# Cross-attention with one PSUM buffer for the scores, the sum of exponentials in PSUM, and another order of work behind the key tiles

## The chip, the core and the metric

The kernel runs on one core of a Trainium2 chip. TensorE (PE in the rows, its weight loads PEld), VectorE (DVE), ScalarE (ACT), GpSimd (POOL) and SyncE (SP, which issues DMAs) each work through a program of their own, in order, and meet only at semaphores. The metric is device time in microseconds (us) from the first to the last instruction of a run.

## What is computed

A layer of gated cross-attention and then a mixture of experts, in float32. What the change touches is the attention: 8 batches of 512 latents, 1024 context rows, 16 heads of 64.

```python
q = (lat @ Wq).reshape(b, n, HEADS, DHEAD).transpose(0, 2, 1, 3)
kv = ctx @ Wkv
k, v = jnp.split(kv, 2, axis=-1)
...
k = apply_rope(k, cos[None, None], sin[None, None])
scale = DHEAD ** (-0.5)
attn = jnp.einsum('bhnd,bhsd->bhns', q, k) * scale
attn = jnp.clip(attn, -11.0, 11.0)
attn = jax.nn.softmax(attn, axis=-1)
out = jnp.einsum('bhns,bhsd->bhnd', attn, v)
out = out.transpose(0, 2, 1, 3).reshape(b, n, INNER)
return out @ Wo + bo
```

## The kernel before

The attention goes through 64 **pairs** of heads, numbered g = 8b + p (batch b, pair p of the batch; m = p mod 4). One pass of the loop is eight **steps** c = 0 to 7, one for each tile of 128 keys, and three pairs are in work at once. In the pass of g, step c

- makes the scores of key tile c of pair g-1 (`scores`, two heads by 512 queries, in one of two PSUM buffers chosen by `c % 2`); ACT takes their exponential into `e[:, c % 4]`, POOL clips it in place to the exponentials of the bounds, and DVE adds it up over the tiles in `e_sum`;
- weighs the values with the exponentials, two steps behind (`ps_o`);
- projects pair g: keys in two halves (`ps_k`, c = 0 and 4), queries (`ps_k` again, c = 2), and for four pairs together the values of one key tile (`ps_v`, c = 3, 5, 6, 7 of m = 0 and c = 1, 3, 5, 7 of m = 1);
- finishes pair g-2: the sums over the keys by a matmul with ones ("den" below, into `ps_y`), their reciprocal on ACT and DVE (`r_den`), the normalised output on POOL (`o_n`), its product with `Wo` in two halves (`ps_y`, c = 5 and 7), and the addition to the rows (DVE `add_result`).

Everything is split into a rounded part and a rest ("hi" and "lo") for the float32r matmuls, so a projection or a score tile is six matmuls. Turning the keys by the rotary table takes all engines: ACT swaps the 32-row quarters of `ps_k` into `k_sw` (four copies), DVE multiplies `ps_k` by the cosine and `k_sw` by the sine (which frees `ps_k`, semaphore `s_cos`), POOL adds, ACT writes the hi part of `k_t` and DVE the lo part (`s_khi`, `s_klo`). The queries stay in `ps_k` until ACT has written the hi part of `q_t` and DVE the lo part (`s_qlo`). So `ps_k` passes from half 0 of the keys to the queries to half 1 of the keys, and each projection waits until DVE has let go of the one before.

Within a step each engine's order is the order of the `if` blocks in its own `step` function; nothing reorders it. From the second batch on, pieces of the router for the batch before (`route`, DVE, with some work on PE in step 4 of p = 2, 3, 4 and 6), the layer norms of the batch after (`prepare`), and its transposes (`turn_rows`, `place_rows`, p = 7 and the first step of p = 0) are put into the same steps.

Of the kernel before, what the change touches and what calls it, by code (L numbers as in the profile page):

```python
# [11 lines left out]
P = 128  # L12
# [694 lines left out]
def attention(nc, pers, rope, ins, wqk_dram, wv_dram, xs_dram, slots_dram, gates_dram, router):  # L707


    with ExitStack() as ctx:  # L710
# [30 lines left out]
        scores = ctx.enter_context(nc.psum_tensor("scores", [P, 2, CH], F32))  # L741
# [25 lines left out]
        OUT = {5: 0, 7: 1}  # L767
# [25 lines left out]
        def value_tile(m, c):  # L793

            if m == 0:
                return {3: 0, 5: 1, 6: 2, 7: 3}.get(c)
            if m == 1:
                return {1: 4, 3: 5, 5: 6, 7: 7}.get(c)
            return None
# [78 lines left out]
        def _(pe):  # L878
# [10 lines left out]

            def step(g, m, c, project, attend, b=None, p=None):  # L890
# [3 lines left out]
                if attend:  # L894
                    pe.wait_ge(s_exp, 1 + g * 8 + c)
                    if c == 0:
                        pe.wait_ge(s_qlo, 1 + g)
                        pe.wait_ge(s_klo, 1 + g * 2)
                    if c == 4:
                        pe.wait_ge(s_klo, 2 + g * 2)  # L900
                    for part, (kp, qp) in enumerate(((0, 0), (0, 1), (1, 0))):
                        for hh in range(2):
                            rows = slice(hh * DH, (hh + 1) * DH)
                            mm = pe.matmul(scores[:, c % 2, hh * N:(hh + 1) * N], k_t[rows, att, kp, c * P:(c + 1) * P],  # L904
                                           q_t[rows, att, qp, :], start=(part == 0), stop=(part == 2))
                    mm.then_inc(s_scores, 1)
# [12 lines left out]
                tile = value_tile(m, c) if project else None  # L919
                if tile is not None:  # L920
                    quad = g // 4
                    if tile == 0:
                        pe.wait_ge(wv_loaded, quad * 16 + 16)
                    if tile == 0 and p == 0:
                        pe.wait_ge(s_affine, 1 + (b + 1) * CHUNKS)
                    pe.wait_ge(s_v, 1 + quad * 8 + tile)
                    k = 0
                    for cc in range(C2):
                        for a, bb in ((0, 0), (0, 1), (1, 0)):
                            mm = pe.matmul(ps_v[:], ctx_t[:, a, cc, tile * P:(tile + 1) * P], wv[:, bb, cc],  # L930
                                           start=(k == 0), stop=(k == 5))
                            k += 1
                    mm.then_inc(s_vp, 1)

                if project and c in (0, 4):
                    half = c // 4
                    if c == 0:
                        pe.wait_ge(w_loaded[jj], (g - jj) // 2 * 16 + 16)
                    else:
                        pe.wait_ge(s_qlo, 2 + g)  # L940
                    pe.wait_ge(s_cos, 1 + g * 2 + half)
                    k = 0
                    for cc in range(C2):
                        for a, bb in ((0, 0), (0, 1), (1, 0)):
                            mm = pe.matmul(ps_k[:], wqk[:, jj, bb, cc, 1], ctx_t[:, a, cc, half * N:(half + 1) * N],  # L945
                                           start=(k == 0), stop=(k == 5))
                            k += 1
                    mm.then_inc(s_k, 1)

                if project and c == 2:  # L950
                    pe.wait_ge(s_cos, 2 + g * 2)
                    k = 0
                    for cc in range(C2):
# [983 lines left out]
```

## Time and profile before

| | us |
|---|---|
| median of 3 runs (lowest, highest) | 2500.61 (2500.23, 2509.32) |
| span of the profiled execution | 2497.7 |
| in it: first query projection to last, 63 passes of the loop | 1790.4 |
| busy in the span: PE / DVE / POOL / ACT | 2279.6 / 2022.6 / 1733.2 / 1541.5 |

The span is from the first to the last instruction of one profiled execution; it lies 2.9 us under the median of the runs. Busy time is no proof that an engine is the bound: matmuls are pipelined, and a row of a matmul overlaps the next one's. Where the rows say x6, that many instructions of a kind were merged, and the time in front is the start of the first.

### The profile page before, as it was taken

The numbers are of one execution on the slowest core, as the hardware profiler recorded it, in microseconds if no ns is written. First come the engines' busy times: TensorE is split into PE (matmuls) and PEld (weight loads), VectorE is DVE, ScalarE is ACT, GpSimd is POOL, SyncE is SP. The second block draws the span as 40 slices with busy tenths as digits, with TensorE's granted clock in tenths as the row PEclk, the third lists the DMA queues.
The fourth block names the chain that finished last, engine by engine and source line by source line (L and its number), as shares of the span: only waits on it lengthen the run. The fifth ranks groups of instructions, "written<-read, shape, count | busy, mean of one in ns | idle before, by whom it ended". The sixth has DMA issues, their size and how long they took to land. (4 is left out here: it accounts for less than half of the span.)

```text
span 2497.7 us, 40655 instructions
## 1 busy us (share of the span) xinstructions
PE 2279.6 (91%) x11366; PEld 1272.1 (51%) x11366; DVE 2022.6 (81%) x3507; ACT 1541.5 (62%) x2620; POOL 1733.2 (69%) x1515
## 2 busy tenths in 40 slices
PE   3999999999999999999999999999997989999990
PEld 2444445444444444454444444444443668987770
DVE  4778787988988898888889888988896757788883
ACT  4667666756676666667666766665662337766660
POOL 2777685588868886877798688868874700277776
PEclk9999999999999999999999999999998999999995
DMA  9533443111211111111111121111114447799994
GB/s 343 192 127 123 144 154 123 39 62 47 73 48 60 43 60 62 64 60 52 58 47 60 46 74 47 60 48 62 51 52 158 160 150 259 262 327 316 331 321 131
DMA packets 163057, 305.76 MB, mean 122 GB/s; under 512 B 19763, under 2 KB 99059, under 8 KB 160115
## 3 DMA queue, kind: packets, MB, share of 16 engines
q1 hardware_dynamic: 134706, 235.40, 27.6%
q0 software_dynamic: 24576, 67.14, 8.2%
q8 instruction: 105, 1.72, 0.3%
q14 instruction: 150, 1.22, 0.2%
q10 hardware_dynamic: 3520, 0.27, 0.1%
HBM read 172.99 MB, written 129.76 MB: 121 GB/s over the span
## 5 line engine op out<-in xcount | busy, mean ns | idle before, releaser
L1140 POOL TENSOR_SCALAR e<-e 128x1024 f32<-128x1024 f32 x512 | 707.7, 1382 | 319.2 <-ACT e L1048 265.9
L1048 ACT ACTIVATE e<-scores 128x1024 f32<-128x1024 f32 x512 | 525.0, 1025 | 425.9 <-PE scores L904 382.2
L1288 DVE TENSOR_TENSOR e_sum<-e_sum,e 128x1024 f32<-128x1024 f32 x384 | 590.6, 1538 | 100.6 <-POOL e L1140 100.3
L969 PE MATMUL ps_o<-e,v 128*64 128x512 f32 x2048 | 558.8, 624 | 7.9 <-POOL e L1140 7.9
L904 PE MATMUL scores<-q_t,k_t 64*128 64x512 f32 x3072 | 503.7, 433 | 15.5 <-issue 9.7
L904 PEld LDWEIGHTS scores<-q_t,k_t 64*128 64x128 f32 x3072 | 253.2, 188 | 376.4 <-issue 288.2
L1883 POOL DMA_INDIRECT more<-results_in_blocks,index x256 | 246.7, 964 | 247.3 <-DMA results_in_blocks<-more 165.5
L1066 ACT ACTIVATE k_sw<-ps_k 32x512 f32<-32x512 f32 x512 | 301.7, 589 | 53.9 <-PE ps_k L945 48.5
L1120 POOL DMA_INDIRECT rows_in_blocks<-room,r_index_now x192 | 257.4, 1340 | 48.9 <-issue 47.9
L1132 POOL TENSOR_TENSOR k_c<-k_c,k_sw 128x512 f32<-128x512 f32 x128 | 192.6, 1505 | 46.7 <-DVE k_sw L1273 43.9
L945 PE MATMUL ps_k<-ctx_t,wqk 128*128 128x512 f32 x768 | 215.2, 416 | 1.0 <-DVE ctx_t L1164 0.3
L930 PE MATMUL ps_v<-wv,ctx_t 128*128 128x512 f32 x768 | 212.7, 412 | 2.4 <-ACT v L1059 2.4
L969 PEld LDWEIGHTS ps_o<-e,v 128*64 128x64 f32 x2048 | 102.1, 135 | 190.5 <-issue 157.5
L1800 PE MATMUL ps_out<-down_all,room 128*128 (+1 forms) x640 | 194.0, 385 | 2.3 <-DVE room L1858 1.4
L930 PEld LDWEIGHTS ps_v<-wv,ctx_t 128*128 128x128 f32 x768 | 134.8, 188 | 72.2 <-issue 45.5
L945 PEld LDWEIGHTS ps_k<-ctx_t,wqk 128*128 128x128 f32 x768 | 137.3, 192 | 65.9 <-issue 39.2
L1825 DVE SCALAR_TENSOR_TENSOR x<-more,gate,x 128x256 f32<-128x256 f32 x256 | 123.1, 481 | 50.7 <-DMA more<-results_in_blocks,index 49.5
L1780 PE MATMUL ps_hid<-x_nat,room 128*128 128x128 f32 x1024 | 157.4, 276 | 1.3 <-DVE room L1854 1.2
L1005 PE MATMUL ps_y<-wo,o_n 128*128 128x256 f32 x512 | 148.3, 413 | 11.2 <-DVE x L1211 7.6
L1278 DVE TENSOR_TENSOR k_t<-k_c,k_t 128x512 fp32r<-128x512 f32 x128 | 122.6, 958 | 42.8 <-ACT k_t L1074 42.7
L1005 PEld LDWEIGHTS ps_y<-wo,o_n 128*128 128x128 f32 x512 | 89.3, 195 | 127.7 <-issue 110.3
L1757 ACT ACTIVATE x_nat<-ps_x 128x256 f32<-128x256 f32 x320 | 121.2, 379 | 49.3 <-PE ps_x L1807 45.3
(286 smaller groups left out, 3498.6 us busy)
## 6 DMA issues: line engine op xcount, KB each, us to landing
rows_in_blocks<-room SPq DMA_DIRECT2D x16, 2560.0 KB, 10.7
x_nat<-rows_in_blocks SPq DMA_DIRECT2D x160, 256.0 KB, 5.1
results_in_blocks<-more SPq DMA_DIRECT2D x80, 512.0 KB, 4.1
wqk<-wqk_pairs SPq DMA_DIRECT2D x65, 512.0 KB, 3.5
wv<-wv_quads SPq DMA_DIRECT2D x17, 1024.0 KB, 4.8
x_nat<-in_ctx SPq DMA_DIRECT2D x9, 1024.0 KB, 7.8
wo<-in_L_xattn_Wo SPq DMA_DIRECT2D x66, 128.0 KB, 3.3
down_all<-in_L_ffn_down_w SPq DMA_DIRECT2D x16, 512.0 KB, 6.1
```

The lines of the kernel that those rows point to most:

```text
L904: mm = pe.matmul(scores[:, c % 2, hh * N:(hh + 1) * N], k_t[rows, att, kp, c * P:(c + 1) * P], q_t[rows, att, qp, :], start=(part == 0), s ...
L930: mm = pe.matmul(ps_v[:], ctx_t[:, a, cc, tile * P:(tile + 1) * P], wv[:, bb, cc], start=(k == 0), stop=(k == 5))
L945: mm = pe.matmul(ps_k[:], wqk[:, jj, bb, cc, 1], ctx_t[:, a, cc, half * N:(half + 1) * N], start=(k == 0), stop=(k == 5))
L969: mm = pe.matmul(ps_o[hh * DH:(hh + 1) * DH, :], v[:, tile, buf, hh * DH:(hh + 1) * DH], e[:, tile % 4, hh * N:(hh + 1) * N], start=(tile ...
L1005: mm = pe.matmul(ps_y[:, i, :], o_n[:, t * P:(t + 1) * P], wo[:, jj], start=True, stop=True)
L1048: act.activation(e[:, c % 4], scores[:, c % 2], ACT.Exp, scale=SCALE).then_inc(s_exp, 1)
L1066: st = act.activation(k_sw[to], ps_k[of], ACT.Copy)
L1120: pool.indirect_dma_start(xs_dram, bass.IndirectOffsetOnAxis(ap=router.index_now[:, t, k:k + 1], axis=0), router.rows[:, t], None).then_in ...
L1140: pool.tensor_scalar(e[:, c % 4], e[:, c % 4], EXP_HI, EXP_LO, ALU.min, ALU.max).then_inc(s_clip, 1)
L1288: dve.tensor_tensor(total, e[:, 0] if c == 2 else total, e[:, tile % 4], ALU.add).then_inc(s_sum, 1)
L1800: pe.matmul(ps_y[:, i % 4, 0:D], act_g[:, i % 4], w, start=True, stop=True).then_inc(s_dn, 1)
L1883: pool.indirect_dma_start(land[:, k], None, y_dram[0:blocks_of(b, k) * P, :], bass.IndirectOffsetOnAxis(ap=at, axis=0)).then_inc(y_in[k], 16)
```

## The change

The two score buffers become one, and the two PSUM banks set free hold `e_acc`, in which DVE now adds the exponentials; only the last addition of a pair (step 0 of the next pass) writes `e_sum` in SBUF. With one buffer, the scores of a tile wait for the exponential of the tile before (`2 + g * 8 + c` in place of `1 + ...`).

PE's order in a step changes. Behind the scores of an even step stand the projections, and the product with `Wo` (half 0 in step 6, half 1 in step 0 of the next pass). Behind the scores of an odd step stand the value products of two key tiles, and den in step 1. Value projections move to the end of their steps (steps 4, 6, 7 of m = 0, steps 0, 2, 4, 6 of m = 1, step 0 of m = 2).

The other engines follow. ACT takes the exponential first in every step, then the rest; the swaps of a key half are spread over two or three steps, the exponential that gives the seed of the reciprocal and the hi part of the queries go to step 3, and the hi part of the second key half to step 0 of the next pass. On DVE the multiplications by cosine and sine go from steps 1 and 5 to steps 2 and 7, behind the addition of that step, the reciprocal to step 3, the lo part of the queries to step 4, both behind the addition of their step, the lo parts of the keys to steps 5 and 1, `add_result` to steps 7 and 1. On POOL the clip comes first in every step, and the rest moves by a step.

```diff
-        scores = ctx.enter_context(nc.psum_tensor("scores", [P, 2, CH], F32))
+        scores = ctx.enter_context(nc.psum_tensor("scores", [P, CH], F32))
+        e_acc = ctx.enter_context(nc.psum_tensor("e_acc", [P, CH], F32))
...
+            return {(0, 4): 0, (0, 6): 1, (0, 7): 2, (1, 0): 3, (1, 2): 4, (1, 4): 5, (1, 6): 6, (2, 0): 7}.get((m, c))
...
+            def score_tile(g, att, c):
+                pe.wait_ge(s_exp, 2 + g * 8 + c)
...
+            def project_keys(g, jj, half):
+                if half == 0:
+                    pe.wait_ge(w_loaded[jj], (g - jj) // 2 * 16 + 16)
+                else:
+                    pe.wait_ge(s_qlo, 2 + g)
+                pe.wait_ge(s_cos, 1 + g * 2 + half)
...
+            def project_queries(g, jj):
+                pe.wait_ge(s_cos, 2 + g * 2)
...
+            def weighted_values(g, m, c):
+                pe.wait_ge(s_clip, 1 + g * 8 + c)
...
+                for tile in ((c + 5) % 8, (c + 6) % 8):
+                    for hh in range(2):
+                        mm = pe.matmul(ps_o[hh * DH:(hh + 1) * DH, :], v[:, tile, buf, hh * DH:(hh + 1) * DH],
+                                       e[:, tile % 4, hh * N:(hh + 1) * N], start=(tile == 0), stop=(tile == 7))
...
+                if c == 0 and exists(g - 3):
+                    pe.wait_ge(s_on, 2 + (g - 1) * 2 + 2)
+                    pe.wait_ge(s_add, 2 + (g - 1) * 2 + 1)
...
+            SWAP = {0: (0, 0, 1), 1: (0, 2, 3), 4: (1, 0), 5: (1, 1, 2), 6: (1, 3)}
...
+                if c == 3 and tail:
+                    act.wait_ge(s_log, g + 1)
+                    act.activation(r_den[:], r_den[:], ACT.Exp, scale=-1.0).then_inc(s_seed, 1)
+                if project and c == 3:
+                    act.wait_ge(s_q, g + 1)
+                    act.activation(q_t[:, jj, 0], ps_k[:], ACT.Copy).then_inc(s_qe, 1)
...
+                if (attend and c >= 2) or (tail and c == 0):
+                    tile = (c + 7) % 8
+                    dve.wait_ge(s_clip, 2 + g * 8 + c)
...
+                    dve.tensor_tensor(e_sum[:] if c == 0 else e_acc[:], e[:, 0] if c == 2 else e_acc[:], e[:, tile % 4],
+                                      ALU.add).then_inc(s_sum, 1)
+                if project and c in (2, 7):
...
+                if c == 7 and tail:
+                    add_result(g, 0)
+                if c == 3 and tail:
                     dve.wait_ge(s_seed, g + 1)
...
-                if project and c == 2:
+                if project and c == 4:
                     dve.wait_ge(s_qe, g + 1)
```

**DVE, steps 2 to 4 of one pass.** Before, from the multiplication by the cosine of the first key half (step 1) to the lo part of that half (step 4):

```order
L1272 TENSOR_TENSOR k_c<-ps_k,cos_t 128x512 [waits s_klo,s_swapped]
L1273 TENSOR_TENSOR k_sw<-k_sw,sin_t 128x512
L1288 TENSOR_TENSOR e_sum<-e 128x1024 [waits s_den,s_clip]
L1291 TENSOR_TENSOR o_n<-ps_y,r_den 128x512 [waits s_seed]
L1293 SCALAR_TENSOR_TENSOR r_den<-o_n,r_den 128x512 [waits s_part]
L1297 TENSOR_TENSOR q_t<-ps_k,q_t 128x512 [waits s_qe]
L1288 TENSOR_TENSOR e_sum<-e_sum,e 128x1024 [waits s_sum,s_clip]
L1278 TENSOR_TENSOR k_t<-k_c,k_t 128x512 [waits s_khi]
```

The same instructions in the changed kernel, where the first row is the first addition of the pair:

```order
L1307 TENSOR_TENSOR e_acc<-e 128x1024 [waits s_sum,s_clip]
L1314 TENSOR_TENSOR k_c<-ps_k,cos_t 128x512 [waits s_klo,s_swapped]
L1315 TENSOR_TENSOR k_sw<-k_sw,sin_t 128x512
L1307 TENSOR_TENSOR e_acc<-e_acc,e 128x1024 [waits s_sum,s_clip]
L1320 TENSOR_TENSOR o_n<-ps_y,r_den 128x512 [waits s_seed]
L1322 SCALAR_TENSOR_TENSOR r_den<-o_n,r_den 128x512 [waits s_part]
L1307 TENSOR_TENSOR e_acc<-e_acc,e 128x1024 [waits s_sum,s_clip]
L1326 TENSOR_TENSOR q_t<-ps_k,q_t 128x512 [waits s_qe]
L1299 TENSOR_TENSOR k_t<-k_c,k_t 128x512 [waits s_khi]
```

The cosine now stands behind the first addition instead of ahead of it, and between the reciprocal and the lo part of the queries stands the addition of tile 3.

**PE, from the queries to the second key half.** Before, in a pass without value projections (L904 scores, L955 queries, L969 value products, L945 keys):

```order
L955 MATMUL ps_k<-lat_t,wqk 128x512 [waits s_cos]
L955 MATMUL ps_k<-lat_t,wqk 128x512 x5
L969 MATMUL ps_o<-e,v 64x512 [waits s_oraw,s_clip]
L969 MATMUL ps_o<-e,v 64x512
L904 MATMUL scores<-q_t,k_t 128x512 [waits s_exp]
L904 MATMUL scores<-q_t,k_t 128x512 x5
L969 MATMUL ps_o<-e,v 64x512 [waits s_clip]
L969 MATMUL ps_o<-e,v 64x512
L904 MATMUL scores<-q_t,k_t 128x512 [waits s_klo,s_exp]
L904 MATMUL scores<-q_t,k_t 128x512 x5
L945 MATMUL ps_k<-ctx_t,wqk 128x512 [waits s_cos,s_qlo]
```

And in the changed kernel (L896 scores, L919 queries, L948 value products, L909 keys):

```order
L919 MATMUL ps_k<-lat_t,wqk 128x512 [waits s_cos]
L919 MATMUL ps_k<-lat_t,wqk 128x512 x5
L896 MATMUL scores<-q_t,k_t 128x512 [waits s_exp]
L896 MATMUL scores<-q_t,k_t 128x512 x5
L948 MATMUL ps_o<-e,v 64x512 [waits s_oraw,s_clip]
L948 MATMUL ps_o<-e,v 64x512 x3
L896 MATMUL scores<-q_t,k_t 128x512 [waits s_klo,s_exp]
L896 MATMUL scores<-q_t,k_t 128x512 x5
L909 MATMUL ps_k<-ctx_t,wqk 128x512 [waits s_cos,s_qlo]
```

The value products of tiles 0 and 1 stand in one block behind the scores of step 3; the wait of the second key half for `s_qlo` is the same as before.

## Rows read from the trace of the kernel before

**Rows 1.** Windows, batch 4, query projection to query projection: length, PE, PEld, DVE, ACT, POOL busy; PE clock, DMA.

```profile
946.39:977.34 30.95, 30.95 (x142) 15.51 (x141) 27.77 (x53) 19.86 (x29) 18.88 (x16) 1.00 0.19 62
...
1005.09:1035.43 30.34, 26.16 (x117) 11.59 (x115) 25.06 (x39) 16.60 (x23) 27.42 (x27) 0.89 0.13 44
...
1147.11:1178.66 31.55, 27.64 (x136) 13.75 (x134) 27.57 (x32) 24.06 (x34) 18.99 (x15) 0.95 0.13 40
sum 232.27, PE 222.28 PEld 107.87 DVE 200.65 ACT 151.71 POOL 183.94; mean PE 27.79 PEld 13.48 DVE 25.08 ACT 18.96 POOL 22.99
```

**Rows 2.** Timeline, PE in the passes p = 4 and 5: start, length, line, operation.

```profile
1090.47 1.08 PE L969 MATMUL ps_o<-e,v 128*64 128x512 f32 x4
1091.38 1.03 PE L977 MATMUL ps_y<-e_sum,ones_dh 128*64 128x512 f32 x4
1092.34 0.96 PE L904 MATMUL scores<-q_t,k_t 64*128 64x512 f32 x6
1093.23 1.65 PE L955 MATMUL ps_k<-lat_t,wqk 128*128 128x512 f32 x6
1094.82 1.08 PE L969 MATMUL ps_o<-e,v 128*64 128x512 f32 x4
1095.83 0.96 PE L904 MATMUL scores<-q_t,k_t 64*128 64x512 f32 x6
...
1106.32 1.13 PE L1005 MATMUL ps_y<-wo,o_n 128*128 128x256 f32 x4
```

**Rows 3.** Timeline, steps 1 to 4 of p = 3, all engines.

```profile
1033.25 1.03 ACT L1048 ACTIVATE e<-scores 128x1024 f32<-128x1024 f32 x1
...
1034.48 1.04 POOL L1140 TENSOR_SCALAR e<-e 128x1024 f32<-128x1024 f32 x1
...
1034.53 0.96 PE L904 MATMUL scores<-q_t,k_t 64*128 64x512 f32 x6
...
1035.62 1.03 ACT L1048 ACTIVATE e<-scores 128x1024 f32<-128x1024 f32 x1 [0.36 <-PE scores L904]
...
1035.98 1.21 DVE L1288 TENSOR_TENSOR e_sum<-e 128x1024 f32<-128x1024 f32 x1
1036.54 0.62 ACT L1051 ACTIVATE r_den<-r_den 128x512 f32<-128x512 f32 x1
...
1037.19 0.69 DVE L1291 TENSOR_TENSOR o_n<-ps_y,r_den 128x512 f32<-128x512 f32 x1
...
1037.92 0.69 DVE L1293 SCALAR_TENSOR_TENSOR r_den<-o_n,r_den 128x512 f32<-128x512 f32 x1
...
1038.53 0.68 DVE L1297 TENSOR_TENSOR q_t<-ps_k,q_t 128x512 fp32r<-128x512 f32 x1
...
1040.82 1.66 PE L945 MATMUL ps_k<-ctx_t,wqk 128*128 128x512 f32 x6
```

**Rows 4.** Groups by line and form, 100 to 1844 us, DVE and POOL: busy us, mean ns.

```profile
L1288 DVE TENSOR_TENSOR e_sum<-e_sum,e 128x1024 f32<-128x1024 f32 x366 | 565.1, 1544 | 95.8 <-POOL e L1140 95.8
L1211 DVE SCALAR_TENSOR_TENSOR x<-ps_y,minus_gate,x 128x512 f32 x95 | 70.7, 744 | 31.7 <-PE ps_y L1005 30.3 <-issue 0.7
L312 DVE TENSOR_SCALAR rows_now<-x,r_moments,r_rstd 128x256 f32 x24 | 25.1, 1084 | 5.5 <-POOL r_rstd L304 5.5
L1140 POOL TENSOR_SCALAR e<-e 128x1024 f32<-128x1024 f32 x487 | 673.2, 1382 | 294.5 <-ACT e L1048 242.3 <-DVE index L543 25.6
```

**Rows 5.** Groups by line and form, the same stretch, ACT.

```profile
L1066 ACT ACTIVATE k_sw<-ps_k 32x512 f32<-32x512 f32 x488 | 287.5, 589 | 50.8 <-PE ps_k L945 45.6
L1019 ACT ACTIVATE affine<-ps_v,shift,gain 128x512 f32<-128x512 f32 x42 | 32.5, 773 | 3.1 <-DVE ctx_t L1164 3.0
L346 ACT ACT_TABLE_LOAD x7 | 9.0, 1283 | 0.1
```

**Rows 6.** Timeline, PE behind the last pass: the same block after two idle times.

```profile
1869.71 1.98 PE L977 MATMUL ps_y<-e_sum,ones_dh 128*64 128x512 f32 x4 [3.00 <-DVE e_sum L1288]
...
1892.52 1.08 PE L977 MATMUL ps_y<-e_sum,ones_dh 128*64 128x512 f32 x4 [1.79 <-DVE e_sum L1288]
```

More of the change, by code:

```diff
@@ new lines, in project_keys @@
+            def project_keys(g, jj, half):
[4 more added lines that the diff above has]
+                pe.wait_ge(s_cos, 1 + g * 2 + half)
+                k = 0
+                for cc in range(C2):
+                    for a, bb in ((0, 0), (0, 1), (1, 0)):
+                        mm = pe.matmul(ps_k[:], wqk[:, jj, bb, cc, 1], ctx_t[:, a, cc, half * N:(half + 1) * N],
+                                       start=(k == 0), stop=(k == 5))
+                        k += 1
+                mm.then_inc(s_k, 1)
@@ L894, in step @@
                 if attend:
[L895 to L906, printed above, removed]
+                    score_tile(g, att, c)
+                if c == 0 and exists(g - 3):
+                    pe.wait_ge(s_on, 2 + (g - 1) * 2 + 2)
+                    pe.wait_ge(s_add, 2 + (g - 1) * 2 + 1)
+                    for i in range(2):
+                        mm = pe.matmul(ps_y[:, i, :], o_n[:, (2 + i) * P:(3 + i) * P], wo[:, att], start=True, stop=True)
+                    mm.then_inc(s_out, 1)
                 chunk = chunk_at(b, p, c) if project else None
@@ L917, in step @@
                     pe.wait_ge(t_lo, b * CHUNKS + (4 if c == 0 else 6))
[L919 to L933, printed above, removed]
@@ L935, in step @@
-                if project and c in (0, 4):
[L936 to L948, printed above, removed]
@@ L973, in step @@
[L973 to L979 removed]
+                if project and c in (0, 4):
+                    project_keys(g, jj, c // 4)
+                if project and c == 2:
+                    project_queries(g, jj)
@@ new lines, in step @@
+                if c % 2 and (attend if c >= 3 else tail):
+                    weighted_values(g, m, c)
+                if c == 1 and tail:
+                    pe.wait_ge(s_add, 2 + g * 2)
+                    pe.wait_ge(s_sum, g * 7 + 4)
+                    for hh in range(2):
+                        mm = pe.matmul(y_flat[hh * DH:(hh + 1) * DH], ones[:], e_sum[:, hh * N:(hh + 1) * N],
+                                       start=True, stop=True)
+                    mm.then_inc(s_den, 1)
@@ L1006, in step @@
+                tile = value_tile(m, c) if project else None
+                if tile is not None:
+                    project_values(g, b, p, tile)
+                if c == 7 and not attend and not project:
+                    pe.wait_ge(s_on, 2 + g * 2 + 2)
+                    pe.wait_ge(s_add, 2 + g * 2 + 1)
+                    for i in range(2):
+                        mm = pe.matmul(ps_y[:, i, :], o_n[:, (2 + i) * P:(3 + i) * P], wo[:, jj], start=True, stop=True)
                     mm.then_inc(s_out, 1)
@@ L1294, in step @@
                                              op0=ALU.subtract, op1=ALU.mult).then_inc(s_rec, 1)
-                if project and c == 2:
+                if project and c == 4:
                     dve.wait_ge(s_qe, g + 1)
```

200 lines of the change are left out of this document (97 added, 103 removed).

## The prediction

> **What bounds the kernel now.** I read the windows from one query projection to the next first, because they show pass by pass whether TensorE ever stops. In batch 4 the eight passes take 232.27 us, of which PE is busy 222.28 [rows 1]; the pass p = 0 is busy 30.95 of 30.95 us, and p = 1, 4 and 5 are as full. The idle time, 10.0 us a batch, lies in p = 2, 3, 6 and 7. In p = 2 and 7 the granted clock is 0.89 and 0.95 as well; 0.11 x 30.34 + 0.05 x 31.55 = 4.9 us is what half clock can cost there at most, part of it falling into idle time. I take 13 us a batch as the cost of all waits of before (between 10.0 and 14.9). So half of the passes can gain nothing from a wait taken away, only from shorter work on PE, and each new wait in them is paid in full.
>
> Second, the PE timeline gives each block's cost, start to start, when nothing is waited for [rows 2]: scores 0.89 us, a projection 1.59, the value products of a tile 1.01 (0.91 ahead of den, which has the same shape), den 0.96. A product with Wo is 1.13 long; with the 0.07 by which blocks overlap it costs 1.06.
>
> Third, the timeline of all engines over steps 1 to 4 gives the latencies [rows 3]. The scores start at 1034.53, their exponential 1.09 later, the seed (L1051) 0.92 after that, the first DVE instruction of the reciprocal 0.65 after the seed's start, the second 0.73 later, the lo part of the queries 0.61 later. It ends at 1039.21, and the second key half, which waits for it, starts at 1040.82: there are 1.61 us to spare, so the wait is not seen.
>
> **The change, part by part.** All times below are from the start of the scores of the step named.
>
> Value products in twos: the first of the two tiles has one of its own shape behind it and should cost 0.91, the second 1.01, so 1.92 in place of 2.02. Four a pass save 0.4, a batch 3.2 us. No row shows two tiles in one block; the bounds are 0 and twice this.
>
> The second key half (step 4) must wait for the lo part of the queries, as before, but DVE now makes that in step 4 instead of step 2. From the scores of step 3: exponential 1.09, seed 0.92, reciprocal 0.65 + 0.73, then 0.61 to the next DVE instruction, which is now the addition of tile 3 (length 1.21; with the 0.08 by which DVE instructions overlap, 1.13), then the lo part 0.68: 5.81 us. PE gets there after scores, value products and scores, 0.89 + 1.92 + 0.89 = 3.70. It waits 2.1 us in every pass, 16.9 us a batch. The clip of tile 3 ends earlier (1.09 + 1.03 + 0.20 + 1.04 = 3.4, against 4.0 where the addition starts) and hides. Bounds: 2.0 if two tiles cost 2.02; 2.5 if the addition takes its mean of 1.54 [rows 4].
>
> What that addition takes is the one place where the change should help: additions with both inputs in SBUF take 1.54 us in the mean and clips 1.38 [rows 4], where undisturbed ones take 1.21 and 1.04 [rows 3]. I take the short one, since an addition out of PSUM is nearer to the cosine's multiplication, which no row shows stretched. The Trainium skill ("SBUF — State Buffer", Who interferes with whom) says that a VectorE instruction with two SBUF inputs contends with a GpSimd instruction that reads SBUF, whole instruction against whole instruction, and that one with at most one SBUF input does not. By it the wait is 2.1; if it did not hold for `e_acc`, 2.5 and some 26 us more in all.
>
> The queries (step 2) wait for the cosine, which stands behind the addition of tile 1. From the scores of step 1: two swap pieces of 0.59 [rows 5] stand ahead of the exponential and start where the first key half ends, so it starts at about 1.25 and ends at 2.28; the clip starts 0.20 later and takes 1.04 [rows 3], to 3.52; addition 1.13, cosine 0.69, to 5.34. PE is there after scores, two tiles ahead of den, den and scores: 0.89 + 1.82 + 0.96 + 0.89 = 4.56. It waits 0.8; where a value projection lies between (m = 1 and 2) the swaps are done in time and it is 0.6. In the mean 0.7, 5.6 us a batch; bounds 0.4, and 1.05 with clips at their mean. Before, the cosine stood ahead of the addition, and PE did not wait.
>
> Half 1 of the product with Wo (step 0 of the next pass) waits for `add_result` of half 0, now last in DVE's step 7. The scores of step 7 start where the exponential of tile 6 ends; clip 0.20 + 1.04, addition 1.13, cosine 0.61, sine 0.61 to 1.1 (both inputs in SBUF, with a clip in the way), `add_result` 0.74 [rows 4]: 4.3 to 4.8 against 0.89 + 1.92 + 0.89 = 3.70. I take 0.85, in the four passes of a batch with no value projection in steps 6 and 7: 3.4 us (bounds 0 and 4.4).
>
> One score buffer: the scores of a tile start at the earliest 1.09 + 1.03 = 2.12 after those before. Behind them lie 1.59 of projection or 1.92 of value products, 2.48 or more together, which hides it, but in step 6 only 0.89 + 1.06 = 1.95: 0.2 in four passes, 0.8 us.
>
> Four passes have more on the same chains. In p = 0 the last transposed chunk's two ACT instructions (0.77 [rows 5] and a copy like the seed's 0.62 [rows 3]) stand ahead of the exponential of step 1: 1.4. In p = 2 the router's two `rows_now` instructions, 1.08 each [rows 4], stand between reciprocal and addition: 2.2, and since the wait then exceeds 4 us I add 2.0 for half clock, as p = 2 has it now. In p = 4 two table loads of 1.28 [rows 5] stand between the exponentials of steps 5 and 6, with no second score buffer to work ahead into: 1.0 after the value projection behind them. Together 6.6, between 0 and 10.
>
> The sum for a batch: 16.9 + 5.6 + 3.4 + 0.8 + 6.6 = 33.3 of new waits, less the 13 of old ones (all taken as absorbed), less 3.2 saved: +17.1 us. Eight batches: +137 on 2497.7, 2634.6 us of span; with the 2.9 us between span and median, **2637 us**. Loads, the experts and the DMA queues keep their work; SP's weight loads wait for `s_k` and `s_out`, which come later with PE.
>
> **The rivals.**
>
> *Only the wait for the lo part stays.* The others have margins of under 1 us, and DVE or POOL may be faster than their rows. Then 16.9 + 4.2 (p = 2) - 13 - 3.2 = +4.9 a batch: 2540 us. Against it: each other wait comes out of undisturbed lengths already. 0.10.
>
> *Faster.* Additions without the collision give DVE back up to 0.3 us each and POOL as much; if DVE ran so far ahead that the lo part ended within 3.70 us of the scores of step 3, the 13 us of old waits and 3.2 of work would go: 2500.6 - 8 x 16.2 = 2371, or half of it, 2436. It decides at 3.70; the chain is 5.81 with every length undisturbed already, so a link would have to go, not get shorter. 0.06.
>
> *Half clock behind each wait.* After an idle time of 3.00 us den takes 1.98 in place of 1.08, after 1.79 it takes 1.08 [rows 6]. Waits of 2.1 lie between, nearer to the second. If the clock fell each time, with 1.9 us lost as over the blocks behind the 3.00, 56 passes more would pay: +106, 2743. The Trainium skill ("TensorE: Matmul & The Clock Gate", What's actually happening) has the array throttled by default and released by activity, which agrees with the row after 3.00 us. 0.12.
>
> *No difference,* by chance of the margins: 0.04.
>
> **How the numbers follow.** The forecast gets 0.68, with 2575 to 2710 as its own range. With every term at its low end the sum is 2485, at its high end 2770; several would have to err together for either. 2540 to 2740 leaves out the faster case and no difference (0.10), some of the first rival (0.04) and half of the clock (0.06). Half a per cent, 12 us, is about what a measurement tells here. Slower by more: 0.68 + 0.10 + 0.12 = 0.90; faster 0.06; within 0.04.
>
> **What would show it.** Right: in p = 0, 1, 4 and 5 PE is no longer full; the waits show L909 (second key half) behind DVE L1326 with some 2 us in every pass, L919 behind the cosine L1314, L963 behind `add_result` L1239; the additions fall to about 1.2 us and the clips to 1.1. Wrong: L909 starts without idle time, or the clock of the passes falls to 0.9 and below.

## The result, and the profile after

The changed kernel takes **2722.38 us** (median of 4 runs, 2706.97 to 2729.61) against 2502.03 for the kernel before on the same chip: 1.086 times its time, 95% interval 1.082 to 1.090. The forecast was 2637 us with a range of 2540 to 2740, so direction and range were right and the predicted time 85 us too low. The narrower range that the forecast gave to its own sum, 2575 to 2710, ends 12 us below the result.

All of the loss lies in the attention. From the first query projection, at 53.82 us, to the last, at 2072.45, the changed kernel needs 2018.6 us where the one before needed 1790.4: 228.2 us more, and its span of 2725.2 is 227.5 longer. That is 28.5 us for each of the eight batches, where the forecast had 17.1. The windows of that stretch, before and after (length, then busy us of PE, PEld, DVE, ACT, POOL; the granted clock stands third from the end):

```profile
53.17:1843.61 1790.44, 1723.57 (x8064) 835.60 (x8065) 1512.60 (x2107) 1175.66 (x1650) 1371.27 (x1126) 0.98 0.23 76
```

```profile
53.82:2072.45 2018.63, 1719.88 (x8065) 920.64 (x8065) 1281.22 (x2111) 1176.30 (x1649) 1154.38 (x1128) 0.94 0.20 68
```

PE is busy for the same time in both, so the loss is idle time of PE: 66.9 us before, 298.8 after. That the busy time is the same is a balance: shorter value products against more half clock (granted 0.94 in place of 0.98).

The waits of PE in the changed kernel, over that stretch (what waited and for whom: us in total, times, longest):

```profile
PE ps_k L909 <- DVE q_t L1326: 162.8, 61, 6.3
PE ps_k L919 <- DVE k_c L1314: 62.9, 64, 4.7
PE ps_y L963 <- DVE x L1239: 31.6, 32, 1.1
PE scores L896 <- issue: 10.2, 5, 2.2
PE ps_y L1012 <- DVE x L1239: 10.0, 7, 1.4
PE ps_y L1002 <- ACT r_prob L346: 9.9, 7, 1.4
...
PE scores L896 <- ACT e L1067: 1.5, 3, 1.1
```

The first three lines are the three waits that the forecast named: second key half for the lo part of the queries, queries for the cosine, half 1 of the product with `Wo` for `add_result`. The last line is the single score buffer: scores waited for an exponential three times in 64 passes.

The windows of batch 4 after, which answer to [rows 1], for p = 0, 2, 6 and 7:

```profile
1066.47:1098.69 32.22, 29.49 (x134) 15.86 (x134) 23.68 (x50) 17.50 (x26) 15.63 (x14) 0.95 0.11 36
...
1130.98:1164.03 33.05, 24.31 (x115) 12.30 (x115) 21.08 (x30) 16.67 (x24) 22.55 (x27) 0.90 0.15 53
...
1259.02:1287.81 28.79, 24.45 (x126) 12.89 (x126) 19.77 (x28) 16.80 (x24) 20.41 (x20) 1.00 0.17 61
1287.81:1325.76 37.95, 30.01 (x134) 15.64 (x134) 23.08 (x31) 25.56 (x38) 13.40 (x14) 0.87 0.16 50
sum 259.29, PE 219.71 PEld 117.53 DVE 169.08 ACT 151.98 POOL 156.05; mean PE 27.46 PEld 14.69 DVE 21.13 ACT 19.00 POOL 19.51
```

No pass is full any more: PE is idle for 259.29 - 219.71 = 39.6 us of this batch, against 10.0 before. DVE and POOL are busy for less than before (169 and 156 us against 201 and 184), and yet PE waits more for DVE. A smaller busy share of an engine doesn't mean that it delivers sooner.

The chain of steps 2 to 4, which answers to [rows 3], here in p = 4 (all engines):

```profile
1192.88 0.97 PE L896 MATMUL scores<-q_t,k_t 64*128 64x512 f32 x6
1193.79 1.94 PE L948 MATMUL ps_o<-e,v 128*64 128x512 f32 x8
...
1193.97 1.02 ACT L1067 ACTIVATE e<-scores 128x1024 f32<-128x1024 f32 x1 [1.46 <-PE scores L896]
...
1194.89 0.62 ACT L1079 ACTIVATE r_den<-r_den 128x512 f32<-128x512 f32 x1
...
1195.55 0.69 DVE L1320 TENSOR_TENSOR o_n<-ps_y,r_den 128x512 f32<-128x512 f32 x1 [0.38 <-ACT r_den L1079]
...
1195.65 0.96 PE L896 MATMUL scores<-q_t,k_t 64*128 64x512 f32 x6
1196.27 0.69 DVE L1322 SCALAR_TENSOR_TENSOR r_den<-o_n,r_den 128x512 f32<-128x512 f32 x1
1196.31 1.78 POOL L1164 TENSOR_TENSOR k_c<-k_c,k_sw 128x512 f32<-128x512 f32 x1
...
1196.88 1.22 DVE L1307 TENSOR_TENSOR e_acc<-e_acc,e 128x1024 f32<-128x1024 f32 x1
1198.01 0.68 DVE L1326 TENSOR_TENSOR q_t<-ps_k,q_t 128x512 fp32r<-128x512 f32 x1
...
1198.75 1.64 PE L909 MATMUL ps_k<-ctx_t,wqk 128*128 128x512 f32 x6 [2.13 <-DVE q_t L1326]
```

Read from the scores of step 3 at 1192.88: exponential 1.09 later, seed 0.92, reciprocal 0.66 and 0.72, addition 0.61, lo part 1.13, second key half 0.74. That makes 5.87 us where the forecast had 5.81, and a wait of 2.13 where it had 2.1. The two value tiles in one block take 1195.65 - 1193.79 = 1.86 us instead of 2.02.

Clip and addition, the groups that answer to [rows 4], from the page:

```profile
L1160 POOL TENSOR_SCALAR e<-e 128x1024 f32<-128x1024 f32 x512 | 539.1, 1053 | 773.5 <-ACT e L1067 759.6
L1307 DVE TENSOR_TENSOR e_acc<-e_acc,e 128x1024 f32<-128x1024 f32 x320 | 392.5, 1227 | 436.0 <-POOL e L1160 435.9
```

The clip went from 1.38 to 1.05 us, the addition from 1.54 to 1.23.

### The profile page after: what moved, and what is told of

It reads as the page before. It is cut to its first block and busy times, and to the rows that moved or that the text cites. A ratio compares the mean times of both kernels' runs of the same rounds, so it can differ in the third digit from the quotient of the medians.

```text
span 2725.2 us, 40707 instructions
## 1 busy us (share of the span) xinstructions
PE 2272.3 (83%) x11366; PEld 1358.5 (50%) x11366; DVE 1782.0 (65%) x3507; ACT 1541.9 (57%) x2620; POOL 1506.3 (55%) x1515
## 3 DMA queue, kind: packets, MB, share of 16 engines
q14 instruction: 149, 1.22, 0.1%
## 5 line engine op out<-in xcount | busy, mean ns | idle before, releaser
L1160 POOL TENSOR_SCALAR e<-e 128x1024 f32<-128x1024 f32 x512 | 539.1, 1053 | 773.5 <-ACT e L1067 759.6
L1307 DVE TENSOR_TENSOR e_acc<-e_acc,e 128x1024 f32<-128x1024 f32 x320 | 392.5, 1227 | 436.0 <-POOL e L1160 435.9
L896 PE MATMUL scores<-q_t,k_t 64*128 64x512 f32 x3072 | 506.1, 435 | 14.5 <-issue 10.2
L948 PE MATMUL ps_o<-e,v 128*64 128x512 f32 x2048 | 498.5, 607 | 0.3 <-ACT v L1102 0.3
L896 PEld LDWEIGHTS scores<-q_t,k_t 64*128 64x128 f32 x3072 | 254.9, 189 | 330.5 <-issue 190.5
L909 PE MATMUL ps_k<-ctx_t,wqk 128*128 128x512 f32 x768 | 261.9, 486 | 169.0 <-DVE q_t L1326 165.4
L909 PEld LDWEIGHTS ps_k<-ctx_t,wqk 128*128 128x128 f32 x768 | 164.9, 224 | 229.0 <-DVE q_t L1326 191.0
L1148 POOL DMA_INDIRECT rows_in_blocks<-room,r_index_now x192 | 242.5, 1263 | 41.0 <-issue 39.6
L948 PEld LDWEIGHTS ps_o<-e,v 128*64 128x64 f32 x2048 | 125.2, 137 | 240.3 <-issue 235.5
L1164 POOL TENSOR_TENSOR k_c<-k_c,k_sw 128x512 f32<-128x512 f32 x128 | 196.1, 1532 | 64.9 <-DVE k_sw L1315 58.5
L934 PEld LDWEIGHTS ps_v<-wv,ctx_t 128*128 128x128 f32 x768 | 156.1, 206 | 49.7 <-issue 12.5
L1307 DVE TENSOR_TENSOR e_acc<-e 128x1024 f32<-128x1024 f32 x64 | 78.9, 1233 | 129.6 <-POOL e L1160 129.6
L919 PE MATMUL ps_k<-lat_t,wqk 128*128 128x512 f32 x384 | 110.8, 426 | 62.9 <-DVE k_c L1314 62.9
L1102 ACT ACTIVATE v<-ps_v 128x512 f32<-128x512 f32 x128 | 76.6, 599 | 141.1 <-PE ps_v L934 140.8
```

Of the source, the lines that this page charges most:

```text
L896: mm = pe.matmul(scores[:, hh * N:(hh + 1) * N], k_t[rows, att, kp, c * P:(c + 1) * P], q_t[rows, att, qp, :], start=(part == 0), stop=(pa ...
L948: mm = pe.matmul(ps_o[hh * DH:(hh + 1) * DH, :], v[:, tile, buf, hh * DH:(hh + 1) * DH], e[:, tile % 4, hh * N:(hh + 1) * N], start=(tile ...
L1148: pool.indirect_dma_start(xs_dram, bass.IndirectOffsetOnAxis(ap=router.index_now[:, t, k:k + 1], axis=0), router.rows[:, t], None).then_in ...
L1160: pool.tensor_scalar(e[:, c % 4], e[:, c % 4], EXP_HI, EXP_LO, ALU.min, ALU.max).then_inc(s_clip, 1)
L1307: dve.tensor_tensor(e_sum[:] if c == 0 else e_acc[:], e[:, 0] if c == 2 else e_acc[:], e[:, tile % 4], ALU.add).then_inc(s_sum, 1)
```

## The experiments

The theory was that the new places of three DVE steps cost the time, through waits of PE and the half clock behind some of them. The rivals were the single score buffer, the sums in PSUM, and a clock that falls whatever the waits do. Medians of each kernel, and ratios to the kernel before measured beside it:

| kernel | us | ratio (95%) |
|---|---|---|
| PSUM part alone, old order | 2482.93 | 0.992 (0.991, 0.994) |
| new order alone (two buffers, sums in SBUF) | 2863.87 | 1.144 (1.142, 1.145) |
| new order, one buffer, sums in SBUF | 2857.77 | 1.142 (1.140, 1.144) |
| changed, lo part two places earlier | 2507.92 | 1.002 (1.001, 1.003) |
| changed, lo part one place earlier | 2557.99 | 1.022 (1.021, 1.024) |
| changed, cosine first | 2727.99 | 1.088 (1.086, 1.091) |
| changed, three moves | 2441.07 | 0.975 (0.973, 0.976) |
| changed, four moves | 2428.43 | 0.971 (0.969, 0.972) |
| four moves, router's transposes later | 2417.57 | 0.966 (0.963, 0.969) |
| four moves, two buffers, sums in SBUF | 2561.87 | 1.023 (1.020, 1.025) |
| five moves, two buffers, sums in SBUF | 2535.30 | 1.012 (1.010, 1.013) |
| five moves, sums in PSUM | 2430.17 | 0.970 (0.968, 0.972) |

**The lo part of the queries early.** ACT's hi part goes behind the logarithm of step 2, DVE's lo part ahead of the reciprocal of step 3:

```diff
-                if project and c == 3:
+                if project and c == 2:
                     act.wait_ge(s_q, g + 1)
...
+                if project and c == 3:
+                    dve.wait_ge(s_qe, g + 1)
...
                 if c == 3 and tail:
                     dve.wait_ge(s_seed, g + 1)
...
-                if project and c == 4:
-                    dve.wait_ge(s_qe, g + 1)
```

> Part undone: the hi part of the queries is written at the end of step 2 on ACT and the lo part on DVE in step 3, behind the addition of that step but ahead of the reciprocal; all else as in the changed kernel. Theory (the second key half waits for the lo part because its chain runs through the exponential of tile 3, the seed, the reciprocal and one more addition): the wait of the second key half, 21.4 us a batch in the changed kernel, falls to under 0.3 us a pass; 2722 - 8 x 21.4 = 2551 us, and with full clock back behind those waits (at most 8 us a batch) down to 2490. So 2490 to 2555. Rival (the single score buffer holds PE back): the idle time reappears ahead of the scores, 2690 to 2725. Rival (half clock is a state that these waits do not cause): 2551 or a little above, the clock in the passes p = 0, 1 and 5 still 0.95.

Measured: 2507.92 us, 214 less and inside the theory's band. Of the waits of PE over the attention, that of the second key half:

```profile
PE ps_k L909 <- DVE q_t L1320: 6.3, 6, 1.1
```

L909 fell from 162.8 us to 6.3, the other two stayed (62.0 us at L919, 33.2 at L963), and none came at the scores. One wait, set by where DVE makes one operand, holds nearly the whole loss. 157 us of the 214 are the wait itself (less the 14.5 that now appear in p = 2, where the router's transposes, L320, wait for their rows); some 70 us are left, and I put them down to the clock.

**A smaller dose.** The lo part goes ahead of the addition of tile 3 alone, and stays behind the reciprocal:

```diff
-                if project and c == 4:
+                if project and c == 3:
                     dve.wait_ge(s_qe, g + 1)
```

> A smaller dose of the first experiment: the lo part of the queries stays behind the reciprocal, but goes ahead of the addition of tile 3 (step 3 instead of step 4). Theory: the wait of the second key half shrinks by the one addition, 1.13 us, from 2.13 to 1.0 a pass (9 us a batch, 72 in all), and with it the half clock behind it in p = 0, 1, 4, 5 and 7 goes (some 6 us a batch): 2595 to 2625 us, no second key half at half clock but in p = 2. Rival (clock lost whatever the wait's length): 2650. Rival (a chain behind the addition takes its place): 2700 or more.

Measured: 2557.99 us, 37 under the band. Its longest wait, and its windows for p = 0 and 7 of batch 4 and for the whole attention:

```profile
PE ps_k L909 <- DVE q_t L1326: 66.6, 53, 2.8
```

```profile
982.54:1012.35 29.81, 28.04 (x135) 15.14 (x135) 23.67 (x50) 17.53 (x26) 15.67 (x14) 1.00 0.12 39
...
1189.24:1221.21 31.97, 25.91 (x134) 13.09 (x135) 22.94 (x31) 25.49 (x38) 13.47 (x14) 1.00 0.19 58
```

```profile
54.25:1909.59 1855.34, 1648.53 (x8065) 873.07 (x8065) 1277.16 (x2111) 1176.84 (x1649) 1157.24 (x1128) 0.99 0.21 74
```

The wait fell by 162.8 - 66.6 = 96 us: 1.13 in an ordinary pass, as expected, and more in p = 2, where the router's two `rows_now` instructions now follow the lo part, and in p = 7, where the whole 2.65 went; I had left both out. The other 164 - 96 = 68 us are clock: in p = 0, 1, 2 and 7 of batch 4 the granted clock of 0.95, 0.95, 0.90 and 0.87 became 1.00, 1.00, 0.94 and 1.00, and PE's busy time over the attention, with the same matmuls, fell by 71 us (1719.88 to 1648.53). So in the changed kernel half clock costs some 8.5 us a batch, and it goes with the length of the wait. The rival "clock lost whatever the wait's length" falls.

**The cosine ahead of the addition.** In step 2 DVE's block for cosine and sine stands ahead of the addition, in step 7 it stays behind it:

```diff
+                if project and c == 2:
+                    half = c // 4
...
                 if (attend and c >= 2) or (tail and c == 0):
                     tile = (c + 7) % 8
...
-                if project and c in (2, 7):
+                if project and c == 7:
                     half = c // 4
```

> Part undone: in step 2 DVE multiplies by cosine and sine ahead of the addition of tile 1, as before the change; all else as in the changed kernel. Theory (the queries wait for the cosine only because the first addition and the clip ahead of it are in the way): that wait, 7.4 us a batch, goes; 2722 - 8 x 7.4 = 2663 us, 2645 to 2675. The wait of the second key half stays at 2.1 us, as it is counted from the scores of step 3. Rival (the swaps themselves come late, since two of them wait behind the exponential of tile 1): the wait stays at over 0.5 us a pass, 2700 to 2725. Rival (the addition, now later, delays the next link): the wait of the second key half grows by what this one loses, 2722.

Measured: 2727.99 us, no gain, so my theory of a wait that can be taken away by itself fell for the whole kernel, and the second rival's outcome held, though by another link than it named. L919's wait went from 62.9 us to 8.9, L909's from 162.8 to 204.8, and the clock took the rest. The timeline of DVE, POOL and PE in p = 4 of batch 4, from the scores of step 2:

```profile
1181.17 0.96 PE L896 MATMUL scores<-q_t,k_t 64*128 64x512 f32 x6
...
1181.39 1.00 POOL L1148 DMA_INDIRECT rows_in_blocks<-room,r_index_now  x1 [0.27 <-issue]
...
1183.66 0.96 PE L896 MATMUL scores<-q_t,k_t 64*128 64x512 f32 x6
...
1183.77 0.72 POOL L102 TENSOR_TENSOR power<-power,minus_half 128x2 f32<-128x2 f32 x1
1184.58 1.04 POOL L1160 TENSOR_SCALAR e<-e 128x1024 f32<-128x1024 f32 x1
1185.74 1.23 DVE L1314 TENSOR_TENSOR e_acc<-e_acc,e 128x1024 f32<-128x1024 f32 x1 [2.08 <-POOL e L1160]
...
1187.08 1.27 POOL L1164 TENSOR_TENSOR k_c<-k_c,k_sw 128x512 f32<-128x512 f32 x1
1187.60 1.30 DVE L1329 SCALAR_TENSOR_TENSOR r_den<-o_n,r_den 128x512 f32<-128x512 f32 x1
...
1190.69 2.93 PE L909 MATMUL ps_k<-ctx_t,wqk 128*128 128x512 f32 x6 [3.30 <-DVE q_t L1333]
```

The queries no longer wait, so PE reaches the scores of step 3 a microsecond sooner; but the addition of tile 2 ahead of the reciprocal waits for its clip, and that doesn't move with PE. The exponential of the tile ends at 1183.36, but GpSimd starts the clip at 1184.58 only, behind a scatter of routed rows (L1148) and two instructions of the next batch's layer norm (L102). And the second instruction of the reciprocal takes 1.30 us instead of 0.69 beside the key addition L1164. From the scores of step 2 to the second key half it is 1190.69 - 1181.17 = 9.5 us; in the changed kernel it is 9.4 (1198.75 - 1189.35). So these two waits, one after the other on one chain, are not two gains: what the first gives, the second takes. And the longer second wait, 3.30 us, puts the key half at 2.93 instead of 1.64 us.

That holds from batch 2 on. The scatters begin there, and in batch 1 the move did gain (the eight passes of batch 1, changed kernel and this one):

```profile
287.73:543.82 256.09, 221.46 (x1040) 119.10 (x1040) 159.72 (x259) 152.22 (x216) 122.29 (x121) 0.95 0.31 106
```

```profile
280.21:527.86 247.65, 219.28 (x1041) 117.77 (x1041) 159.89 (x259) 152.16 (x214) 117.63 (x120) 0.95 0.33 110
```

There, in p = 3, 4 and 6, the clip starts 0.2 us behind the exponential and the second key half waits 2.05 us as before, so the 8.4 us are about what the theory forecast (7.4 a batch). This fits GpSimd's scatters as the link that takes the gain away, but no run here leaves them out; other work begins in batch 2 as well.

**New order alone, and what the second buffer does.** Two score buffers and an SBUF tensor for the running sum, and then the same with one buffer:

```diff
-        scores = ctx.enter_context(nc.psum_tensor("scores", [P, CH], F32))
-        e_acc = ctx.enter_context(nc.psum_tensor("e_acc", [P, CH], F32))
+        scores = ctx.enter_context(nc.psum_tensor("scores", [P, 2, CH], F32))
+        e_acc = sb("e_acc", [P, CH])
...
-                pe.wait_ge(s_exp, 2 + g * 8 + c)
+                pe.wait_ge(s_exp, 1 + g * 8 + c)
```

> The PSUM part undone, the new order of work kept: two score buffers chosen by c % 2, the scores wait for the exponential two tiles back, the running sum in an SBUF tensor of its own. Theory (order, not buffers): the waits for lo part and cosine stay, since each is counted from scores that PE reaches in its own order; additions back at some 1.5 us lengthen them by 0.3 to 0.4 a pass; only the waits of step 6 and of p = 4 (1.2 us a batch) go. 2715 to 2775 us. Rival (the single buffer is what costs): 2480 to 2560 us. Rival (the collision of additions and clips costs nothing on the path): 2700 to 2722.

> The changed kernel with one difference: the running sum in an SBUF tensor in place of PSUM; one score buffer as in the changed kernel. Between it and the kernel with two score buffers and the same sums in SBUF (2864 us) stands the second buffer alone, between it and the changed kernel (2722) the place of the sum alone. Theory (the place of the sum makes the whole difference, because the addition of tile 3 meets the key addition of GpSimd and takes 2.3 us instead of 1.2, which takes the wait of the second key half to 3.2 us and its matmuls to half clock): 2855 to 2885. Rival (the second buffer does harm or good by itself): outside that; 2722 to 2750 if the two buffers were what cost 140 us.

Measured: 2863.87 and 2857.77 us. The first is 89 us over its band; the second lies in its own. With sums in SBUF the second score buffer is worth nothing (the 6 us lie within the overlap of the two intervals), so the single buffer is cleared, and the place of the sum makes 135 us. Why, the timeline of p = 4 with two buffers shows:

```profile
1269.62 1.77 POOL L1164 TENSOR_TENSOR k_c<-k_c,k_sw 128x512 f32<-128x512 f32 x1
1270.19 2.29 DVE L1307 TENSOR_TENSOR e_acc<-e_acc,e 128x1024 f32<-128x1024 f32 x1
...
1273.13 2.93 PE L909 MATMUL ps_k<-ctx_t,wqk 128*128 128x512 f32 x6 [3.21 <-DVE q_t L1326]
```

The addition out of SBUF takes 2.29 us where the one out of PSUM took 1.22 beside the same key addition, at the same place in the chain; the wait grows from 2.13 to 3.21, and the key half takes 2.9 us, half clock throughout, in 38 of 64 passes (19 in the changed kernel). I had priced the addition by its mean, 1.54; the one on the path was the one that collides. Over the attention, with one buffer and SBUF sums, PE waited

```profile
PE ps_k L909 <- DVE q_t L1326: 211.8, 61, 5.9
...
PE ps_y L963 <- DVE x L1239: 60.3, 39, 2.7
```

which is 49 us more at L909 and 29 at L963 than in the changed kernel. PE's busy time over the attention is longer by 40 us (1759.64 against 1719.88) for the same matmuls, which I put down to the clock, as the key halves at 2.93 us suggest; the last 17 of the 135 were not followed. The Trainium skill ("SBUF — State Buffer", Who interferes with whom) has it that a VectorE instruction with two SBUF inputs contends with a GpSimd one that reads SBUF, and a `tensor_tensor` with at most one SBUF input doesn't; the additions of 2.29 and 1.22 us agree.

**The PSUM part alone, in the old order.** Before's order, with one buffer and `e_acc` in PSUM:

```diff
-                    pe.wait_ge(s_exp, 1 + g * 8 + c)
+                    pe.wait_ge(s_exp, 2 + g * 8 + c)
...
-                    dve.tensor_tensor(total, e[:, 0] if c == 2 else total, e[:, tile % 4], ALU.add).then_inc(s_sum, 1)
+                    dve.tensor_tensor(e_sum[:] if c == 0 else e_acc[:], e[:, 0] if c == 2 else e_acc[:], e[:, tile % 4],
+                                      ALU.add).then_inc(s_sum, 1)
```

> The PSUM part of the change alone, in the order of the kernel before: one score buffer (scores wait for the exponential of the tile before), additions into a PSUM tensor, the last one into SBUF. Theory (one buffer is nearly free, since 2.12 us from scores to scores are mostly covered): only steps 3 and 6 without a value projection have 0.89 + 1.01 = 1.90 between two scores, so 0.2 us in some ten places of a batch, 2 us a batch or 16 in all, against shorter additions and clips that give back up to as much of the old waits: 2490 to 2520 us, additions at 1.2 and clips at 1.05 us. Rival (the single buffer is what costs in the changed kernel): each tile's scores late by 0.5 us or more, 2600 to 2700. Rival (the additions were what held PE back before): below 2480.

Measured: 2482.93 us, 20 under the kernel before, 7 under the theory's band and 3 over the last rival's. The longest waits of PE in the kernel before, over the attention, and then in this one:

```profile
PE ps_y L320 <- DVE rows_now L312: 22.2, 7, 3.4
PE ps_y L977 <- DVE e_sum L1288: 13.5, 17, 1.2
```

```profile
PE ps_y L320 <- DVE rows_now L312: 16.0, 7, 2.4
...
PE scores L905 <- ACT e L1049: 10.7, 52, 1.1
```

One buffer costs the 10.7 us of the last line, 0.2 at a time; the wait of den for the last addition (L977) is gone, that at L320 shorter, and the passes p = 3 (24.0 us in place of 25.0) and, in most batches, p = 2 are shorter with them. So this half of the change is a gain, and the other half the loss.

**The three moves together, then a fourth.** The lo part as in the first experiment, cosine first in step 2, and

```diff
+                if c == 7 and tail:
+                    add_result(g, 0)
                 if (attend and c >= 2) or (tail and c == 0):
                     tile = (c + 7) % 8
```

with the same two lines behind the addition taken out.

> Three positions of the new order undone together, PSUM part and value products in twos kept: lo part of the queries in step 3 ahead of the reciprocal (its hi part at the end of step 2), cosine and sine ahead of the addition in step 2, add_result of half 0 ahead of the addition in step 7. Theory: the three waits (21.4 + 7.4 + 4.2 = 33.0 us a batch) go; 2722 - 264 = 2458 us, with the clock back down to 2395: below the kernel before, so 2395 to 2465. Rival (waits move to the next link, the single score buffer or the normalised output): 2490 to 2600. Rival (clock lost for another reason than these waits): 2458 to 2500, with granted clock under 0.97 in the passes without waits.

Then the lo part at the end of step 2, ahead of the addition of tile 2:

> On top of the three moves (2441 us): the lo part of the queries at the end of step 2 on DVE, ahead of the addition of tile 2. Theory: the waits of the second key half that the three moves left (0.64 in p = 0, 0.44 in p = 1, 1.93 in p = 2, 0.25 and 0.19 in p = 3 and 4, 3.5 us a batch) go: 2441 - 28 = 2413, 2405 to 2430 us. Rival (the addition of tile 2 and the reciprocal, now later, delay the product with Wo or an exponential): 2436 or more.

Measured: 2441.07 and 2428.43 us, both in their bands and both below the kernel before. Of the waits of PE with four moves, over the attention, the first:

```profile
PE ps_y L320 <- DVE rows_now L312: 24.8, 7, 3.8
```

L909's wait for the lo part and L963's for `add_result` are gone from the list, and L919's is down to 10.0 us. The three moves together gain 281 us, where the lo part alone gained 214 and the cosine alone nothing; how the other 67 divide between the cosine and `add_result` was not measured. What is left first is p = 2, where the router's transposes wait 3.5 us for its rows.

**The router's transposes behind the value products of step 5.**

```diff
-                if routed(b) and c == 4 and p in (2, 3, 4, 6):
+                if routed(b) and c == 4 and p in (4, 6):
...
                     weighted_values(g, m, c)
+                if routed(b) and c == 5 and p in (2, 3):
+                    pe.wait_ge(s_rec, g + 1)
+                    router.turn(pe, b - 1, p - 2, y_flat)
```

> On top of the four moves (2428 us): the router's transposes of p = 2 and 3 go from step 4 to the end of step 5 on PE, behind the value products, since in p = 2 they wait 3.5 us for the router's normalised rows there. Theory: scores and value products of step 5 (2.8 us) fill that wait, so 2.5 to 3.5 us in seven batches and the half clock behind the wait (1.3 to 1.9 us) go: 2428 - 7 x 4.5 = 2397, 2390 to 2410 us. Rival (the product with Wo in step 6 now waits for ACT's copy of the transposed rows, as ACT has swaps ahead of it): 2415 to 2430.

Measured: 2417.57 us, the fastest, 11 below and not 31, in the rival's band. The wait of the transposes fell to 6.0 us in all, but the product with `Wo` now waits 7.2 us for ACT's copy, as the rival said.

**The place of the sum where the order is good.** Four moves with two buffers and SBUF sums; then cosine and sine ahead of the addition in step 7 too (five moves), with SBUF and with PSUM sums:

> The kernel with the four moves (2428 us), but with two score buffers and the running sum in SBUF: what the place of the sum is worth when no chain runs through an addition. Theory (the sum in SBUF costs 135 to 140 us in the changed kernel only because the lo part of the queries and add_result stand behind additions there): here the lo part and add_result stand ahead of them, so additions of 1.55 us, up to 2.3 where one meets the key addition of GpSimd, lie beside work of PE; 2430 to 2490 us. Rival (the collisions cost PE as much in any order): 2550 to 2570. Rival (the second score buffer gains more than the collisions cost): below 2425.

> The kernel with four moves, two score buffers and sums in SBUF (2562 us), with one move more: in step 7 too DVE multiplies by cosine and sine ahead of the addition. Theory (it lost 134 us because the cosine of the second key half still stood behind an addition, so that the next first key half waited 0.6 to 2.2 us in five passes): those waits, 6.5 us a batch, go, and most of the half clock with them: 2450 to 2510 us. Rival (collisions of SBUF sums with GpSimd delay PE in any order): 2540 to 2570, the waits at other places.

> The kernel with four moves and sums in PSUM (2428 us), with the same move in step 7. Theory: no first key half waits there, so nothing is gained; 2420 to 2435 us. Rival (add_result, now 1.4 us later, makes the product with Wo in step 0 wait): 2440 to 2470.

Measured: 2561.87, 2535.30 and 2430.17 us. My theory missed twice, and the first time lies in the rival's band, the second 5 us under it: with sums in SBUF the moves don't bring the time under before's. In the first the cosine of step 7 stood behind an addition; with that moved, its wait went, and another came (the longest wait of the first, then of the second):

```profile
PE ps_k L909 <- DVE k_c L1323: 47.2, 37, 2.4
```

```profile
PE ps_y L963 <- DVE x L1239: 69.7, 39, 3.2
```

The third lies where it was expected. So the PSUM sum is worth 135 us in the changed order and, together with the loss of a buffer, 133 and 105 in the two better ones and 20 in the old one. That it is the collisions' delay of DVE and POOL, met now at one place and now at another, fits the clip's 1.34 us and the addition's 1.64 in the last SBUF kernel; why the old order bears it so much better was not isolated.

## Why the prediction was right, and what was mis-sized

Per batch, forecast against the changed kernel (totals of its waits divided by eight, or by seven where a piece of the router is there in seven batches only):

| term | forecast | measured |
|---|---|---|
| second key half for the lo part (with p = 2) | 16.9 + 2.2 | 162.8 + 3.6 = 166.4 in all, 20.8 |
| queries for the cosine (with p = 0) | 5.6 + 1.4 | 7.9 |
| product with `Wo` for `add_result` | 3.4 | 4.0 |
| single score buffer | 0.8 | 0.2 |
| table loads in p = 4 | 1.0 | 1.4 |
| half clock | 2.0 | 8.5 |
| old waits absorbed | -13 | -10 |
| value products in twos | -3.2 | -4.8 |
| sum | 17.1 | 28.0 |

(The 3.6 are the same wait where the profile names no releaser. The measured clock is the share that the small dose gave back, 68 us / 8. The -10 is no measurement of its own: it is the forecast's 13 less the waits that are left in p = 7, 10.2 us at the loop's turn, 10.0 of den and 3.8 of a transposed chunk, 24.0 / 8 = 3.0. Four blocks a pass saved 0.15 each.) The stretch itself says 28.5.

- **What bounds the kernel**: right. No engine became the bound; PE waits for chains.
- **The second key half**: mechanism, place and size right, 2.13 us against 2.1. In p = 2 it was 6.1 in the mean of seven batches and not 4.3: in batch 4 the reciprocal itself started 4.05 us behind the scores of step 3 (1132.58), where p = 4 has 2.67, since the addition ahead of it waited for a late clip, and its second instruction took 1.06 instead of 0.69. The clip was late because GpSimd had a scatter of the router and seven instructions of the next batch's layer norm (L102) ahead of it, until 1134.24; that this work delays the chain I had not counted. p = 7 had 2.6.

```profile
1135.48 1.23 DVE L1307 TENSOR_TENSOR e_acc<-e_acc,e 128x1024 f32<-128x1024 f32 x1 [3.96 <-POOL e L1160]
```

- **The addition out of PSUM is short**: right, 1.23 us, and it mattered far more than the 26 us by which I priced the other end: with the sum in SBUF it is 135. Not the mean addition is on the path but the one that meets the key addition.
- **The queries and the product with Wo**: sizes right; but they are not terms beside the first. Taken away alone, the cosine's wait gave nothing over the whole attention, since it lies on the same chain. For the sum of a change that adds both this doesn't show; for undoing one of them it does.
- **Half clock**: this term failed, 2.0 against 8.5, so the rival held in part, and the result lies between the forecast's own range and that rival's 2743. The sign of being wrong that named the clock, 0.9 and below, came in p = 2 (0.90) and p = 7 (0.87) of batch 4. I put it at p = 2 only, reading from [rows 6] that 1.8 us cost nothing and 3.0 do. Waits of 2.1 lie between, and some of them do cost it: p = 0, 1 and 5 fell to 0.95, p = 7 to 0.87, p = 3, 4 and 6 of this batch not at all. A term between two rows should have been shared out, some half of 1.9 us for each of 56 passes, which gives 6.6 a batch more and 2690 us. The 1.9 was misread as well. From the den after the 3.00 us, at 1869.71 [rows 6], to this row are 6.69 us for den, scores, value products and scores, which cost 0.96 + 0.89 + 1.01 + 0.89 = 3.75 by [rows 2]; 2.9 us were lost:

```profile
1876.40 1.08 PE L969 MATMUL ps_o<-e,v 128*64 128x512 f32 x4
```

  With 2.9 the rival's time is 2800, and half of it 2718. That this comes close to 2722 is luck: of the ordinary passes of the changed kernel, one at 0.95 lost some 0.05 x 32.2 = 1.6 us (p = 0).
- **Old waits**: not all were absorbed. The wait at the loop's turn stayed (9.7 us before, 10.2 after), and den in p = 7 waits for `add_result` now, which it did not do before.
- **One score buffer**: priced right, at next to nothing.

## What to carry to other kernels

When an instruction moves on one engine, follow its operand to whoever waits for it and count the whole chain from a fixed point of the waiting engine's program; one place further back behind an addition was worth 164 us here, two places 214. Waits on one chain need not add up when you take them away: look at what else the next link waits for, and undo them together. A layout change and an order change that come as one edit should be measured apart, since here the one gained 20 us and the other lost 361, and the two together lost 220.

## What was not expected of the hardware

Two waits of the same length, in the changed kernel p = 1 and p = 6 of batch 4 (PE's timeline):

```profile
1107.53 2.38 PE L909 MATMUL ps_k<-ctx_t,wqk 128*128 128x512 f32 x6 [2.15 <-DVE q_t L1326]
1109.70 2.44 PE L934 MATMUL ps_v<-wv,ctx_t 128*128 128x512 f32 x6
...
1266.47 1.65 PE L909 MATMUL ps_k<-ctx_t,wqk 128*128 128x512 f32 x6 [2.14 <-DVE q_t L1326]
```

After the first the key half and the values took 2.38 and 2.44 us instead of 1.65 and 1.52 (the same projection at 1100.19, earlier in the pass), half clock for part of both; after the second the key half kept its 1.65. The same place also differs from batch to batch: in p = 4 the key half took 1.64 to 1.67 us in some batches and 2.8 to 2.9 in others behind the same 2.13. Waits of 0.9 to 1.0 us (the small dose) never slowed the key half behind them, waits of 3.2 to 3.3 mostly did. What decides between them at 2.1 stays open. The other surprise is what a collision of two engines can do: the mean of the additions moved by 0.33 us (1.56 in SBUF, 1.23 in PSUM), but the one on the path by 1.07, and with the clock behind it the kernel by 135.
